# Row statistics of the dense update sent through TensorE as 17 float32 columns instead of three bf16 parts

## The chip, the cores and the metric

The kernel runs on one core of one Trainium2 chip. The metric is the device time of one execution in microseconds. A profiled execution also has a span, from its first to its last instruction, which is what the trace shows.

## What is computed

Two graph layers run over 100,000 nodes with 128 features and 25,000 edges sorted by destination. Each adds its result to `x` and normalises every row.

```python
x = _layernorm(x + _L0_gnn_ref(x, edge_index, 100000, L0_gnn_W), axis=-1)
x = _layernorm(x + _L1_gnn_ref(x, edge_attr_128, edge_weight, src, dst, ...), axis=-1)
# _layernorm: (x - mean) / sqrt(var + 1e-05)
# L0: softmax over the edges of each destination, weighted sum of x[src]
# L1: product over the edges of each destination of message terms,
#     then softplus(node_h @ W3 + b3) - log 2
```

Most nodes receive no edge. For these, both layers reduce to two normalisations of the node's own row with one constant row `c` (from `W3` and `b3`) added between them. This is the dense part, and the change touches it alone. The kernel does not apply the first normalisation to the row. It multiplies everything by the first standard deviation `sigma`, so that the second normalisation is taken of `x - mean + sigma*c`, and that sum is put together in PSUM by TensorE.

## The kernel before

**Dense part.** 98 tiles of 1,024 rows, eight rows to a partition, each tile as 128 x 8 x 128 in `xo`. A tile passes four engines:

- VectorE takes `bn_stats` of the eight rows (`dense_stats`, L507), then seven small operations on 128 x 8 values (`stats_part`, L517 to L529), among them twice the mean and the variance `V`.
- ScalarE (`first_rstd`, L1045 to L1047) makes `rstd` and `sigma` of `V`.
- TensorE (`fill`, L1205 and L1206) writes the raw rows into two PSUM banks with an identity product in float32, 512 columns each, and adds `c` as bf16. ScalarE (`square_sums`, L1038) sums the squares of the eight blocks.
- VectorE (`split_stats`, L665 to L677) writes `sigma` and twice the mean, repeated so that they make 32 columns, as three bf16 parts (96 columns, 99 with three columns of ones). TensorE turns these columns into rows with one bf16 product by an identity (`transpose_stats`, L1211), ScalarE copies the result out of PSUM (`copy_stats`, L1053), and one step later TensorE adds `sigma*c - mean` to both banks with two bf16 products by the constant `rhs_sel` (`add_terms`, L1218).
- ScalarE scales the finished banks into `oo` (`dense_out`, L1061), and SyncE stores them.

**Stages.** A first stage of 49 steps (called A1 here) does one dense tile and the search for one group of 512 edges (VectorE L685, L695, L699, L707; TensorE L1229). Then a short softmax, then a second stage of 49 steps (A2) with one dense tile and one group of weighted sums per step (ScalarE L1092, TensorE L1279 and L1288, VectorE L794 and L802). The last stage (B) works on edges only and has none of the changed lines.

**Order.** Every engine's program is written out by hand, and engines wait for each other's semaphores. In step `i` ScalarE does `dense_out` of tile `i-2` (first bank), `first_rstd` of `i`, `dense_out` of `i-2` (second bank), the second deviation of `i-1` (L1028, L1029), `square_sums` of `i`, `copy_stats` of `i`. TensorE does `fill` of `i`, where each bank waits until ScalarE has emptied it (`o_ready`), `add_terms` of `i-1`, in A2 the transposes L1279, then `transpose_stats` of `i`, then the search products (A1) or the transposes L1288 (A2). SyncE loads tile `i+1` once the slot is free.

Of the kernel before, what the change touches and what calls it, by code (L numbers as in the profile page):

```python
# [4 lines left out]
P = 128  # L5
OCT = 8
# [72 lines left out]
def gnn_kernel(nc, x, src_tiles, dst_tiles, next_tiles, weight_tiles, src_flat, dst_flat, weight_flat, attr,  # L79
# [20 lines left out]
    with ctx:  # L100
        def sb(name, shape, dt=F32):
            return ctx.enter_context(nc.sbuf_tensor(name, shape, dt))
# [4 lines left out]
        def sem2(name):  # L107
# [42 lines left out]
        ones_bf = sb("ones_bf", [P, P], BF16)  # L150
        ident_bf = sb("ident_bf", [P, P], BF16)

        rhs_sel = sb("rhs_sel", [P, OCT, F], BF16)
        blk, kind, kind12, cterm, last3 = (sb(n, [P, k]) for n, k in (("blk", OCT), ("kind", 4), ("kind12", 12),
                                                                          ("cterm", F), ("last3", 1)))
        junk = sb("junk", [P, 4, F])
# [29 lines left out]
        def take2(*free, **kw):  # L186
# [6 lines left out]
            take2(OCT) for _ in range(16))  # L193
        stats = take2(4, OCT)
        rest1, rest2 = take2(4 * OCT), take2(4 * OCT)
        parts = take2(P // 2, dt=BF16)
        statsT = take2(P // 2, dt=BF16)
        srcrow = take2(QE, dt=I32)
# [42 lines left out]
        bn_done, stat_T, stat_copied, d_final = (sem(n) for n in ("bn_done", "stat_T", "stat_copied", "d_final"))  # L241
        c_split = sem("c_split")
        c_var, c_var2, c_r, c_r2, c_found, c_score, c_qsum = (
# [38 lines left out]
        VAR2_OPS, VAR2_AT, SCALE_AT = 5, 4, 5  # L282
        SPLIT_OPS = 5
        SETUP_OPS = 10
        BVAR_OPS, BV_AT = 13, 13
# [198 lines left out]
        def _(dve):  # L484
# [7 lines left out]
            ch.add(v.memset(zero_c[:, :], 0.0))  # L492
            for padded in (dhigh, drest, dfirst, parts[0], parts[1]):
                ch.add(v.memset(padded, 0.0))
            ch.settle()
            assert ch.n == SETUP_OPS
            for s in range(2):
                ch.add(v.memset(parts[s][:, TERMS:TERMS + 3], 1.0))
            var, var2 = Chain(dve, c_var, VAR_OPS), Chain(dve, c_var2, VAR2_OPS)
# [99 lines left out]

            rows_ = ident[:, 0:TERMS]  # L600
            ch.add(v.tensor_reduce(blk[:, :], rows_.rearrange("k (g b) -> k b g", b=OCT), AX.X, ALU.add))
            ch.add(v.tensor_reduce(kind12[:, :], rows_.rearrange("k (g b) -> k g b", b=OCT), AX.X, ALU.add))
            ch.add(v.tensor_copy(ident_bf[:, :], ident[:, :]))
            ch.add(v.memset(ctmp2[:, :], 0.0))
            ch.settle()
            ch.link(v.tensor_reduce(kind[:, :], kind12[:, :].rearrange("k (p c) -> k c p", c=4), AX.X, ALU.add))

            ch.add(v.tensor_reduce(last3[:, :], ident[:, TERMS:TERMS + 3], AX.X, ALU.add))
            ch.add(v.tensor_scalar(cterm[:, :], ones[:, :], kind[:, 3:4], -0.5, ALU.mult, ALU.mult))
            ch.add(v.tensor_tensor(kind[:, 0:3], kind[:, 0:3], ident[:, TERMS:TERMS + 3], ALU.subtract))  # L610
            ch.settle()
            ch.link(v.tensor_scalar(blk[:, :], blk[:, :], last3[:, :], None, ALU.add))
            for k in range(3):
                part, left = rhs_sel[:, k, :], crow if k == 0 else ctmp
                ch.link(v.tensor_copy(part, left[:, :]))
                ch.add(v.scalar_tensor_tensor(ctmp2[:, :], part, ident[:, k:k + 1], ctmp2[:, :],
                                              ALU.mult, ALU.add))
                ch.add(v.scalar_tensor_tensor(cterm[:, :], part, kind[:, k:k + 1], cterm[:, :], ALU.mult, ALU.add))
                ch.link(v.tensor_tensor(ctmp[:, :], left[:, :], part, ALU.subtract))
            ch.link(v.memset(b3sum[:, :], 0.0))  # L620
            for k in range(3):
# [11 lines left out]
            split = Chain(dve, c_split, SPLIT_OPS)  # L633
            cf, cs = Chain(dve, c_found, QUAD), Chain(dve, c_score, QUAD)
# [16 lines left out]
            def second_scale(i, s):  # L651
                dve.wait_ge(c_r2, 2 * i + 2)
                var2.add(v.tensor_tensor(scale[s], rstd[s], rstd2[s], ALU.mult))  # L653
                var2.end()

            def split_stats(i, s, between):

                dve.wait_ge(c_r, 3 * i + 3)
                dve.wait_ge(c_var, VAR_OPS * (i + 1))
                wait_past(dve, stat_T, i - 1)  # L660
                split.begin(i)
                n = 4 * OCT
                a0, a1, a2 = (parts[s][:, k * n:(k + 1) * n] for k in range(3))
                whole = stats[s].rearrange("p a b -> p (a b)")
                split.add(v.tensor_copy(a0, whole))  # L665
                between(0)
                split.settle()
                split.add(v.tensor_tensor(rest1[s], whole, a0, ALU.subtract))
                between(1)
                split.settle()  # L670
                split.add(v.tensor_copy(a1, rest1[s]))
                between(2)
                split.settle()
                split.add(v.tensor_tensor(rest2[s], rest1[s], a1, ALU.subtract))
                between(3)
                split.settle()
                split.add(v.tensor_copy(a2, rest2[s]))  # L677
                split.end()

# [30 lines left out]
            def step_a1(i, s, h):  # L710
# [3 lines left out]
                else:  # L714
                    compare_sources(i, s, h)
                split_stats(i, s, lambda n: use_found(k, n + 1) if n < QUAD - 1 and live(k, NO) else None)
                if live(k, NO):
# [90 lines left out]
            def step_a2(i, s, h):  # L808
# [20 lines left out]
                else:  # L829
                    sums(0)  # L830
                    sums(1)
                if live(i, NO):
                    split_stats(i, s, more)
                else:
                    more(0)
                    more(1)
                if live(k, NO):
# [167 lines left out]
        def _(act):  # L1005
# [48 lines left out]

# [135 lines left out]
        def _(pe):  # L1190
# [171 lines left out]
```

## Time and profile before

| what | value |
|---|---|
| median of 3 runs | 1270.79 us (1269.43 to 1277.31) |
| profiled execution, own time | 1271.13 us |
| its span | 1269.3 us |
| busy: VectorE / ScalarE | 90% / 84% of the span |
| busy: GpSimd / TensorE | 63% / 57% |
| mean granted TensorE clock | 0.836 of full |

The span has four parts, as the activity of the engines shows: setup up to about 34 us, A1 up to about 342 us, the softmax up to about 365 us, A2 up to about 705 us, and B up to the end. A busy share over the whole span mixes these, so each stage has to be read from its own rows.

### The profile page before, as it was taken

The page shows a single profiled execution, that of the slowest core. Times are in us where ns is not written, and L with a number is a line of the kernel's source. Part 1 is how long each engine was busy: PE and PEld are TensorE (multiplying, and loading weights), DVE is VectorE, ACT ScalarE, POOL GpSimd, SP SyncE. Part 2 cuts the span into 40 slices and gives each one's busy share as a digit, 9 for nine tenths or more (in the row PEclk, how much of TensorE's full clock was granted, in tenths as well). Part 3 has the DMA queues.
Part 4 walks back from the last instruction along what each step waited for, and adds up shares of the span by engine and source line. Part 5 has one row for each costly group of instructions (what it writes and reads, how often), then busy time and mean ns, then how long its engine had stood idle before and what let it go on. Part 6 is the DMA issues. An engine that isn't in the chain of part 4 may idle for free.

```text
span 1269.3 us, 23562 instructions
## 1 busy us (share of the span) xinstructions
PE 727.8 (57%) x2885; PEld 368.6 (29%) x2915; DVE 1143.2 (90%) x5751; ACT 1069.2 (84%) x4173; POOL 803.8 (63%) x788
## 2 busy tenths in 40 slices
PE   0766677666456666666666255655555555555551
PEld 0333333333222332322322032322333232232330
DVE  6999999999868888888887399999999999999993
ACT  1788888899569999999999378888888889988883
POOL 6777677760005555555555667777777777777634
PEclk9999999999869999999999567667676766768675
DMA  4688888887338878878787433343444444444420
GB/s 136 197 258 257 257 254 258 257 265 221 126 134 266 277 261 273 263 275 273 263 275 240 142 100 112 116 116 119 123 124 124 127 127 125 127 127 128 127 80 30
DMA packets 162495, 233.59 MB, mean 184 GB/s; under 512 B 22551, under 2 KB 102942, under 8 KB 162422
## 3 DMA queue, kind: packets, MB, share of 16 engines
q1 hardware_dynamic: 137334, 194.15, 47.2%
q0 software_dynamic: 25088, 38.81, 11.7%
q14 instruction: 69, 0.57, 0.1%
q8 instruction: 4, 0.07, 0.0%
HBM read 168.40 MB, written 77.09 MB: 193 GB/s over the span
## 4 chain that ended last, share of the span: by engine, by line
POOL 27%; ACT 21%; issue 19%; DVE 17%; DMA 7%; PE 6%; ACTq 1%; SPq 1%; DVEq 0%; POOLq 0%
POOL out_dram L474 15%; POOL gathered L435 12%; ACT work L1061 9%; DMA work<-in_x 6%; ACT ajunk L1038 6%; DVE work L507 4%; PE bank L1205 4%; ACT work L1092 2%; DVE junk L707 2%; DVE junk L695 2%; DVE work L685 1%; ACT work L1045 1%; PE bank L1206 1%; ACT work L1029 1%; ACT work L1028 1%
## 5 line engine op out<-in xcount | busy, mean ns | idle before, releaser
L435 POOL DMA_INDIRECT work<-in_x,xd_idx x196 | 195.5, 997 | 231.3 <-DVE work L802 184.4
L1205 PE MATMUL bank<-work,ident 128*128 128x512 f32 x392 | 235.2, 684 | 172.7 <-ACT work L1061 159.0
L435 POOL DMA_INDIRECT gathered<-node_rows,row_idx x196 | 213.0, 1087 | 68.2 <-issue 68.2
L474 POOL DMA_INDIRECT out_dram<-work,out_idx x196 | 194.2, 991 | 90.0 <-issue 57.3
L435 POOL DMA_INDIRECT gathered<-in_x,src_i x196 | 200.9, 1025 | 67.5 <-issue 60.9
L1038 ACT ACTIVATE ajunk<-bank 128x128 f32<-128x128 f32 x784 | 204.8, 290 | 29.4 <-ACT work L1029 15.5
L1061 ACT ACTIVATE work<-bank,work 128x128 f32<-128x128 f32 x784 | 223.9, 380 | 1.1 <-DVE work L653 0.4
L1303 PE MATMUL bank<-work,w2s 128*128 128x512 f32 x98 | 100.3, 1127 | 215.0 <-DVE work L956 215.0
L507 DVE BATCH_NORM_STATS2 work<-work 128x6 f32<-128x128 f32 x784 | 169.5, 278 | 12.0 <-DMA work<-in_x 10.9
L1038 ACT ACTIVATION_READ_ACCUMULATOR ajunk<-bank 128x1 f32 x784 | 173.4, 221 | 0.0
L1205 PEld LDWEIGHTS bank<-work,ident 128*128 128x128 f32 x392 | 63.7, 201 | 254.9 <-ACT work L1061 162.6
L1121 ACT ACTIVATE work<-work,ones 128x512 f32<-128x512 f32 x147 | 105.8, 720 | 1.7
L1307 PE MATMUL bank<-work,w1s 128*128 128x512 f32 x98 | 92.2, 1045 | 18.2 <-ACT work L1170 18.2
L1119 ACT ACTIVATE work<-work 128x512 f32<-128x512 f32 x147 | 91.6, 623 | 1.7
L1303 PEld LDWEIGHTS bank<-work,w2s 128*128 128x128 f32 x98 | 24.1, 305 | 227.9 <-DVE work L956 128.4
L1314 PEld LDWEIGHTS bank<-w3s,work 128*128 128x128 f32 x392 | 74.3, 264 | 35.2 <-issue 31.7
L1177 ACT ACTIVATE work<-work 128x128 f32<-128x128 f32 x196 | 80.1, 479 | 2.2 <-DVE work L991 2.2
L1092 ACT ACTIVATE work<-gathered,bw 128x128 f32 (+1 forms) x196 | 63.7, 422 | 9.0 <-DVEq L782 8.8
L1314 PE MATMUL bank<-w3s,work 128*128 128x128 f32 x392 | 69.9, 338 | 0.5 <-issue 0.4
L802 DVE SCALAR_TENSOR_TENSOR work<-bank,rden,work 128x128 f32<-128x128 f32 x196 | 67.4, 346 | 1.8 <-PE bank L1288 0.8
L1206 PE MATMUL bank<-c,ones_bf 128*128 128x512 bf16 x169 | 67.6, 400 | 0.0
L945 DVE BATCH_NORM_STATS2 work<-gathered 128x6 f32<-128x128 f32 x196 | 54.0, 276 | 13.6 <-DMA gathered<-node_rows,row_idx 13.6
(208 smaller groups left out, 2085.8 us busy)
## 6 DMA issues: line engine op xcount, KB each, us to landing
work<-in_x SPq DMA_DIRECT2D x98, 512.0 KB
out_dram<-work SPq DMA_DIRECT2D x97, 512.0 KB
work<-in_src_flat SPq DMA_DIRECT2D x49, 256.0 KB, 5.4
work<-decay_flat SPq DMA_DIRECT2D x49, 256.0 KB
node_rows<-work SPq DMA_DIRECT2D x49, 256.0 KB
work<-in_weight_flat SPq DMA_DIRECT2D x49, 256.0 KB, 4.0
work<-cont_flat SPq DMA_DIRECT2D x49, 256.0 KB, 3.9
work<-in_attr SPq DMA_DIRECT2D x48, 256.0 KB, 2.9
```

The source lines that it names most:

```text
L435: nc.gpsimd.indirect_dma_start(dst, None, table, bass.IndirectOffsetOnAxis(ap=idx[:, t:t + 1], axis=0), bounds_check=bound, oob_is_err=Fal ...
L474: nc.gpsimd.indirect_dma_start(out, bass.IndirectOffsetOnAxis(ap=out_idx[:, t:t + 1], axis=0), o[s][:, j, :], None, bounds_check=last_node ...
L507: ins = v.bn_stats(st[s][:, j, :], xo[s][:, j, :])
L1038: qs_c.add(a(ajunk[:, j % 2, :], D[s][j // QUAD][:, (j % QUAD) * P:(j % QUAD + 1) * P], ACT.Square, accum_out=qsum[s][:, j:j + 1]))
L1061: ins = a(oo[s][:, j, :], D[s][b][:, (j % QUAD) * P:(j % QUAD + 1) * P], ACT.Copy, scale=scale[s][:, j:j + 1])
L1092: ins = a(bx[s][:, j, :], G[:, t, :], ACT.Copy, scale=bw[:, t])
L1119: chain.add(a(l, l, ACT.Exp, scale=-1.0))
L1121: chain.add(a(l, l, ACT.Ln, bias=one))
L1205: mm(D[s][b][:, :], ident[:, :], xo[s][:, QUAD * b:QUAD * (b + 1), :], start=True, stop=False)
L1303: mm(Z2[qs][:, :], w2[:, :], h1, start=True, stop=True).then_inc(z2_done, 1)
L1307: mm(Z1[s][:, :], w1[:, :], e0, start=True, stop=True).then_inc(z1_done, 1)
L1314: ins = mm(Z3[qs][:, j * P:(j + 1) * P], prod[qs][:, j * P:(j + 1) * P], w3[:, :], start=False, stop=(j == QUAD - 1))
```

## The change

The statistics are no longer split. `stats` holds 17 float32 columns that matter: eight of `sigma`, eight of twice the mean, one of ones. TensorE transposes these 17 columns as they are, in float32, and `add_terms` multiplies the 17 x 128 result by a float32 `rhs_sel` of 17 rows. The constants are built by other setup operations. `split_stats` goes away, and what was interleaved with its five operations is issued in the same order without them. `transpose_stats` now waits for the statistics themselves, and `stats_part` gets a wait for the transpose of the tile that used the same slot.

```diff
-    TERMS = 3 * 4 * OCT
+    TERMS = 2 * OCT + 1
-        rhs_sel = sb("rhs_sel", [P, OCT, F], BF16)
+        rhs_sel = sb("rhs_sel", [TERMS, OCT, F])
...
-                twice_mean = stats[s][:, 3, :]
+                twice_mean = stats[s][:, OCT:2 * OCT]
+                wait_past(dve, stat_T, i - 1)
...
+            ch.add(v.tensor_scalar(cterm[:, :], crow[0:TERMS, :], ident[0:TERMS, 2 * OCT:TERMS], -1.0, ALU.mult, ALU.mult))
+            ch.add(v.tensor_scalar(halves[:, :], ident[0:TERMS, OCT:2 * OCT], -0.5, None, ALU.mult))
...
+            for j in range(OCT):
+                ch.add(v.scalar_tensor_tensor(rhs_sel[:, j, :], crow[0:TERMS, :], ident[0:TERMS, j:j + 1], cterm[:, :],
+                                              ALU.mult, ALU.add))
             ch.settle()
+            for j in range(OCT):
+                ch.add(v.scalar_tensor_tensor(rhs_sel[:, j, :], ones[0:TERMS, :], halves[:, j:j + 1], rhs_sel[:, j, :],
+                                              ALU.mult, ALU.add))
...
-                ch.add(v.scalar_tensor_tensor(cterm[:, :], part, kind[:, k:k + 1], cterm[:, :], ALU.mult, ALU.add))
...
-            ch.link(v.tensor_tensor(rhs_sel[:, :, :], blk[:, :].unsqueeze(2).to_broadcast([P, OCT, F]),
-                                    cterm[:, :].unsqueeze(1).to_broadcast([P, OCT, F]), ALU.mult))
...
-            def split_stats(i, s, between):
-
-                dve.wait_ge(c_r, 3 * i + 3)
-                dve.wait_ge(c_var, VAR_OPS * (i + 1))
-                wait_past(dve, stat_T, i - 1)
...
-                split.add(v.tensor_copy(a0, whole))
...
-                split.add(v.tensor_tensor(rest1[s], whole, a0, ALU.subtract))
...
-                split.add(v.tensor_copy(a1, rest1[s]))
...
-                split.add(v.tensor_tensor(rest2[s], rest1[s], a1, ALU.subtract))
...
-                split.add(v.tensor_copy(a2, rest2[s]))
...
-                r_c.add(a(stats[s][:, 0:3, :], lnv[s].unsqueeze(1).to_broadcast([P, 3, OCT]), ACT.Exp, scale=0.5))
+                r_c.add(a(stats[s][:, 0:OCT], lnv[s], ACT.Exp, scale=0.5))
...
-                a(statsT[s], psT[:, 0:P], ACT.Copy).then_inc(stat_copied, 1)
+                a(statsT[s], psT[0:TERMS, 0:P], ACT.Copy).then_inc(stat_copied, 1)
...
             def transpose_stats(i, s):
-                pe.wait_ge(c_split, SPLIT_OPS * (i + 1))
+                pe.wait_ge(c_r, 3 * i + 3)
+                pe.wait_ge(c_var, VAR_OPS * (i + 1))
                 wait_past(pe, stat_copied, i)
-                mm(psT[:, 0:P], parts[s], ident_bf[:, :], start=True, stop=True).then_inc(stat_T, 1)
+                nc.tensor.transpose(psT[0:TERMS, 0:P], stats[s][:, 0:TERMS], ident[:, :]).then_inc(stat_T, 1)
...
-                    ins = mm(D[s][b][:, :], statsT[s], rhs_sel[:, QUAD * b:QUAD * (b + 1), :], start=False, stop=True,
+                    ins = mm(D[s][b][:, :], statsT[s], rhs_sel[0:TERMS, QUAD * b:QUAD * (b + 1), :], start=False, stop=True,
```

VectorE's program in one step of A1, from the first use of the search result to the first `bn_stats` (`bank` is PSUM, `work` the shared working memory). Before:

```order
L695 SCALAR_TENSOR_TENSOR junk,hit<-bank,src_code,iota 128x128
L649 TENSOR_TENSOR work<-work 128x8
L665 CAST work<-work 128x32
L695 SCALAR_TENSOR_TENSOR junk,hit<-bank,src_code,iota 128x128
L699 COPY tile<-bank 128x2
L668 TENSOR_TENSOR work<-work 128x32
L695 SCALAR_TENSOR_TENSOR junk,hit<-bank,src_code,iota 128x128
L671 CAST work<-work 128x32
L695 SCALAR_TENSOR_TENSOR junk,hit<-bank,src_code,iota 128x128
L699 COPY tile<-bank 128x2
L674 TENSOR_TENSOR work<-work 128x32
L677 CAST work<-work 128x32
```

The same place of VectorE's program now:

```order
L662 SCALAR_TENSOR_TENSOR junk,hit<-bank,src_code,iota 128x128
L640 TENSOR_TENSOR work<-work 128x8
L662 SCALAR_TENSOR_TENSOR junk,hit<-bank,src_code,iota 128x128
L666 COPY tile<-bank 128x2
L662 SCALAR_TENSOR_TENSOR junk,hit<-bank,src_code,iota 128x128 x2
L666 COPY tile<-bank 128x2
L644 TENSOR_TENSOR work<-work 128x8
```

The five operations of the split are gone and nothing else has changed places (L644 was L653).

TensorE's program in one step of A2, before:

```order
L1205 MATMUL bank<-work,ident 128x512
L1206 MATMUL bank<-c,ones_bf 128x512
L1205 MATMUL bank<-work,ident 128x512
L1206 MATMUL bank<-c,ones_bf 128x512
L1218 MATMUL bank<-rhs_sel,work 128x512 x2
L1279 MATMUL bank<-ident,work 128x128 x4
L1211 MATMUL bank<-ident_bf,work 128x128
L1288 MATMUL bank<-ident,work 128x128 x4
```

The same step of TensorE now:

```order
L1171 MATMUL bank<-work,ident 128x512
L1172 MATMUL bank<-c,ones_bf 128x512
L1171 MATMUL bank<-work,ident 128x512
L1172 MATMUL bank<-c,ones_bf 128x512
L1185 MATMUL bank<-rhs_sel,work 128x512 x2
L1246 MATMUL bank<-ident,work 128x128 x4
L1178 MATMUL bank<-ident,work 17x128
L1255 MATMUL bank<-ident,work 128x128 x4
```

No place has changed on TensorE. `add_terms` (L1185, L1218 before) still has two products of 512 columns and still stands ahead of the transpose of the statistics (L1178, L1211 before), which now writes 17 partitions.

## Rows read from the trace of the kernel before

**Rows 1.** The page's first part: busy time, share of the span, instructions.

```profile
PE 727.8 (57%) x2885; PEld 368.6 (29%) x2915; DVE 1143.2 (90%) x5751; ACT 1069.2 (84%) x4173; POOL 803.8 (63%) x788
```

**Rows 2.** Windows, A1 and A2: length, busy PE, PEld, DVE, ACT, POOL, granted clock, DMA.

```profile
34.00:342.00 308.00, 213.04 (x1201) 102.86 (x1225) 300.56 (x2206) 268.50 (x1452) 186.42 (x182) 0.96 0.79 242
365.00:705.00 340.00, 211.89 (x823) 99.01 (x824) 277.42 (x1435) 317.47 (x1652) 187.82 (x189) 0.96 0.78 261
```

**Rows 3.** Source line L1053, once per tile: in A1, then in A2.

```profile
L1053 ACT ACTIVATE work<-bank x49: 293/328/331, 40.3 to 336.3; 128x128 bf16<-128x128 f32 x49
L1053 ACT ACTIVATE work<-bank x49: 278/327/330, 365.4 to 694.3; 128x128 bf16<-128x128 f32 x49
```

**Rows 4.** Timeline of one A1 step, ScalarE and TensorE: start, length, instruction.

```profile
306.27 0.33 ACT L1053 ACTIVATE work<-bank 128x128 bf16<-128x128 f32 x1
312.26 0.33 ACT L1053 ACTIVATE work<-bank 128x128 bf16<-128x128 f32 x1
...
309.52 1.12 PE L1205 MATMUL bank<-work,ident 128*128 128x512 f32 x2 [0.60 <-ACT work L1061]
310.49 0.38 PE L1206 MATMUL bank<-c,ones_bf 128*128 128x512 bf16 x1
310.70 0.59 PE L1218 MATMUL bank<-rhs_sel,work 128*128 128x512 bf16 x2
311.13 0.22 PE L1211 MATMUL bank<-ident_bf,work 128*128 128x128 bf16 x1
```

**Rows 5.** Timeline of the same step, VectorE, end of the split.

```profile
310.62 0.18 DVE L674 TENSOR_TENSOR work<-work 128x32 f32<-128x32 f32 x1
310.83 0.18 DVE L677 CAST work<-work 128x32 bf16<-128x32 f32 x1
310.93 0.16 DVE L653 TENSOR_TENSOR work<-work 128x8 f32<-128x8 f32 x1
```

**Rows 6.** The chain that ended last, 299 to 311 us: shares by line.

```profile
by line: DVE work L507 25.9%; DVE junk L695 16.2%; DVE junk L707 13.3%; DVE work L685 9.1%; issue 8.1%; DVE work L653 4.0%; DVE work L643 2.6%; DVE tile L699 2.4%; DVE work L646 2.2%; DVE work L674 1.8%; DVE work L668 1.7%; DVE work L671 1.
```

**Rows 7.** Timeline of one A2 step, ScalarE and TensorE.

```profile
659.92 0.33 ACT L1053 ACTIVATE work<-bank 128x128 bf16<-128x128 f32 x1
666.63 0.33 ACT L1053 ACTIVATE work<-bank 128x128 bf16<-128x128 f32 x1
...
664.05 1.12 PE L1205 MATMUL bank<-work,ident 128*128 128x512 f32 x2 [0.17 <-ACT work L1061]
665.23 0.59 PE L1218 MATMUL bank<-rhs_sel,work 128*128 128x512 bf16 x2
665.66 0.60 PE L1279 MATMUL bank<-ident,work 128*128 128x128 f32 x4
666.10 0.22 PE L1211 MATMUL bank<-ident_bf,work 128*128 128x128 bf16 x1
```

**Rows 8.** Waits in A2: VectorE's first split operation, us in total, times, longest.

```profile
DVE work L665 <- ACT work L1047: 40.4, 47, 2.5
```

**Rows 9.** Groups by form on PE in setup: busy, mean ns; 128 and 1 partitions.

```profile
L1194 PE MATMUL bank<-w3s,ones 128*128 128x128 f32 x2 | 0.8, 502 | 16.4 <-DMA b3all<-in_b 16.4
L1195 PE MATMUL bank<-b3row,ones 1*128 1x128 f32 x2 | 0.8, 497 | 0.0
```

**Rows 10.** Groups by form on PE over the span: the float32 transposes.

```profile
L1279 PE MATMUL bank<-ident,work 128*128 128x128 f32 x196 | 29.5, 273 | 0.0
```

**Rows 11.** Timeline in B: a float32 product after a long idle time.

```profile
902.81 2.07 PE L1303 MATMUL bank<-work,w2s 128*128 128x512 f32 x2 [4.53 <-DVE work L956]
```

**Rows 12.** Timeline of VectorE's setup.

```profile
24.30 0.32 DVE L601 TENSOR_REDUCE blk<-ident 128x8 f32<-128x96 f32 x1
...
26.39 0.35 DVE L616 SCALAR_TENSOR_TENSOR ctmp<-rhs_sel,ident,ctmp 128x128 f32<-128x128 bf16 x1
26.66 0.35 DVE L618 SCALAR_TENSOR_TENSOR cterm<-rhs_sel,kind,cterm 128x128 f32<-128x128 bf16 x1
...
33.29 1.23 DVE L628 TENSOR_TENSOR rhs_sel<-blk,cterm 128x1024 bf16<-128x1024 f32 x1
```

More of the change, by code:

```diff
@@ L150, in gnn_kernel @@
         ones_bf = sb("ones_bf", [P, P], BF16)
-        ident_bf = sb("ident_bf", [P, P], BF16)
-        rhs_sel = sb("rhs_sel", [P, OCT, F], BF16)
-        blk, kind, kind12, cterm, last3 = (sb(n, [P, k]) for n, k in (("blk", OCT), ("kind", 4), ("kind12", 12),
-                                                                          ("cterm", F), ("last3", 1)))
+        rhs_sel = sb("rhs_sel", [TERMS, OCT, F])
+        cterm = sb("cterm", [TERMS, F])
+        halves = sb("halves", [TERMS, OCT])
         junk = sb("junk", [P, 4, F])
@@ L193, in gnn_kernel @@
             take2(OCT) for _ in range(16))
[L194 to L197, printed above, removed]
+        stats = take2(3 * OCT)
+        statsT = take2(P, parts=TERMS)
         srcrow = take2(QE, dt=I32)
@@ L241, in gnn_kernel @@
         bn_done, stat_T, stat_copied, d_final = (sem(n) for n in ("bn_done", "stat_T", "stat_copied", "d_final"))
-        c_split = sem("c_split")
         c_var, c_var2, c_r, c_r2, c_found, c_score, c_qsum = (
@@ L282, in gnn_kernel @@
         VAR2_OPS, VAR2_AT, SCALE_AT = 5, 4, 5
-        SPLIT_OPS = 5
-        SETUP_OPS = 10
+        SETUP_OPS = 8
         BVAR_OPS, BV_AT = 13, 13
@@ L492, in _ @@
             ch.add(v.memset(zero_c[:, :], 0.0))
-            for padded in (dhigh, drest, dfirst, parts[0], parts[1]):
+            for padded in (dhigh, drest, dfirst):
                 ch.add(v.memset(padded, 0.0))
@@ L497, in _ @@
             for s in range(2):
-                ch.add(v.memset(parts[s][:, TERMS:TERMS + 3], 1.0))
+                ch.add(v.memset(stats[s][:, 2 * OCT:3 * OCT], 1.0))
             var, var2 = Chain(dve, c_var, VAR_OPS), Chain(dve, c_var2, VAR2_OPS)
@@ L598, in _ @@
             ch.link(v.tensor_scalar(cneg2[:, :], cneg2[:, :], -1.0, None, ALU.mult))
[L600 to L603, printed above, removed]
+            ch.add(v.tensor_scalar(cterm[:, :], crow[0:TERMS, :], ident[0:TERMS, 2 * OCT:TERMS], -1.0, ALU.mult, ALU.mult))
@@ L604, in _ @@
+            ch.add(v.tensor_scalar(halves[:, :], ident[0:TERMS, OCT:2 * OCT], -0.5, None, ALU.mult))
             ch.add(v.memset(ctmp2[:, :], 0.0))
             ch.settle()
[L606 to L610, printed above, removed]
+            for j in range(OCT):
+                ch.add(v.scalar_tensor_tensor(rhs_sel[:, j, :], crow[0:TERMS, :], ident[0:TERMS, j:j + 1], cterm[:, :],
+                                              ALU.mult, ALU.add))
@@ L611, in _ @@
             ch.settle()
-            ch.link(v.tensor_scalar(blk[:, :], blk[:, :], last3[:, :], None, ALU.add))
+            for j in range(OCT):
+                ch.add(v.scalar_tensor_tensor(rhs_sel[:, j, :], ones[0:TERMS, :], halves[:, j:j + 1], rhs_sel[:, j, :],
+                                              ALU.mult, ALU.add))
+            ch.settle()
             for k in range(3):
-                part, left = rhs_sel[:, k, :], crow if k == 0 else ctmp
-                ch.link(v.tensor_copy(part, left[:, :]))
-                ch.add(v.scalar_tensor_tensor(ctmp2[:, :], part, ident[:, k:k + 1], ctmp2[:, :],
+                part, left = b3part, crow if k == 0 else ctmp
+                ch.link(v.tensor_copy(part[:, :], left[:, :]))
+                ch.add(v.scalar_tensor_tensor(ctmp2[:, :], part[:, :], ident[:, k:k + 1], ctmp2[:, :],
@@ L617, in _ @@
                                               ALU.mult, ALU.add))
-                ch.add(v.scalar_tensor_tensor(cterm[:, :], part, kind[:, k:k + 1], cterm[:, :], ALU.mult, ALU.add))
-                ch.link(v.tensor_tensor(ctmp[:, :], left[:, :], part, ALU.subtract))
+                ch.link(v.tensor_tensor(ctmp[:, :], left[:, :], part[:, :], ALU.subtract))
             ch.link(v.memset(b3sum[:, :], 0.0))
@@ L627, in _ @@
             ch.link(v.tensor_copy(c3[:, :, :], ctmp2[:, :].unsqueeze(1).to_broadcast([P, QUAD, F])))
-            ch.link(v.tensor_tensor(rhs_sel[:, :, :], blk[:, :].unsqueeze(2).to_broadcast([P, OCT, F]),
-                                    cterm[:, :].unsqueeze(1).to_broadcast([P, OCT, F]), ALU.mult))
             v.sem_inc(const_ready, 1)
-            split = Chain(dve, c_split, SPLIT_OPS)
             cf, cs = Chain(dve, c_found, QUAD), Chain(dve, c_score, QUAD)
@@ L654, in second_scale @@
                 var2.end()
-            def split_stats(i, s, between):
-                dve.wait_ge(c_r, 3 * i + 3)
-                dve.wait_ge(c_var, VAR_OPS * (i + 1))
-                wait_past(dve, stat_T, i - 1)
[L661 to L664, printed above, removed]
-                split.add(v.tensor_copy(a0, whole))
-                between(0)
-                split.settle()
-                split.add(v.tensor_tensor(rest1[s], whole, a0, ALU.subtract))
-                between(1)
-                split.settle()
-                split.add(v.tensor_copy(a1, rest1[s]))
-                between(2)
-                split.settle()
-                split.add(v.tensor_tensor(rest2[s], rest1[s], a1, ALU.subtract))
-                between(3)
-                split.settle()
-                split.add(v.tensor_copy(a2, rest2[s]))
-                split.end()
             def compare_sources(q, s, h):
@@ L715, in step_a1 @@
                     compare_sources(i, s, h)
-                split_stats(i, s, lambda n: use_found(k, n + 1) if n < QUAD - 1 and live(k, NO) else None)
+                if live(k, NO):
+                    for j in range(1, QUAD):
+                        use_found(k, j)
                 if live(k, NO):
@@ L831, in step_a2 @@
                     sums(1)
[L832 to L836, printed above, removed]
+                for n in range(4):
+                    more(n)
                 if live(k, NO):
```

## The prediction

> **What bounds the kernel now.** The page's first part shows VectorE busy 90% of the span and TensorE 57% [rows 1]. That suggests that work taken from VectorE is gained and that TensorE can take it. The windows by stage say that this can hold in A1 alone: VectorE is busy 300.56 of 308 us there, but in A2 ScalarE is the full engine (317.47 of 340 us) and VectorE is not (277.42) [rows 2]. Stage B has none of the changed lines. The chain of waits agrees for A1, where late steps run through VectorE alone [rows 6]. In A2 VectorE waits at the head of the split for ScalarE, 40.4 us in 47 waits [rows 8]. So the five operations fill idle time there.
>
> Steps are counted by `copy_stats` (L1053, once per tile). In A1 it starts from 40.3 to 336.3 us, 48 intervals of 6.17 us. In A2 it starts from 365.4 to 694.3 us, 48 of 6.85 us [rows 3].
>
> The wait that matters is not a large one before. It is a loop between ScalarE and TensorE: `copy_stats` of tile i, then `dense_out` on ScalarE, which empties the second bank; TensorE fills this bank, runs `add_terms`, then the transpose of the next statistics, and that releases the next `copy_stats`. Before, the loop has slack. In A1 the transpose ends at 311.35 and the next `copy_stats` starts at 312.26, 0.9 us later and one late step of 5.99 us after the one at 306.27 [rows 4]. In A2 the transpose ends at 666.32 and `copy_stats` starts at 666.63: 0.3 us [rows 7].
>
> **The change, part by part.**
>
> *VectorE, the split goes.* L674 to L677 is 0.21 us start to start, L677 to L653 0.10 [rows 5]. I take 0.10 for each of the other three, so 0.6 us a step. In A1 this leaves 5.99 - 0.6 = 5.4 us of VectorE. In A2 it removes nothing from the path.
>
> *TensorE, `add_terms` in float32.* The float32 product of 512 columns (L1205, shown as two records) starts at 309.52, and the bf16 product behind it at 310.49: 0.97 us, with its weight load ahead of it exposed. The bf16 product of the same size takes 310.70 - 310.49 = 0.21 us start to start [rows 4]. Behind other products the load should hide, and I take 4 x 0.215 = 0.86 us. Two of them take 1.72 us in place of 0.43. The bounds are 0.43 (no dearer than bf16) and 2 x 0.97 = 1.94. That only 17 of 128 partitions are used should not help: in setup a float32 product over one partition takes 497 ns and one over 128 takes 502 [rows 9]. I take the upper part of the bracket for this reason.
>
> *The transpose.* A float32 transpose record lasts 273 ns [rows 10], the bf16 one 0.22 us [rows 4]. TensorE's wait for the split becomes a wait for ScalarE's `sigma`, which L1047 makes ahead of the `dense_out` that releases the fill, so it is ready long before. With the hand-over to ScalarE, which I put at 0.10 us (an estimate from VectorE's hand-over to TensorE: L677 ends at 311.01, L1211 starts at 311.13 [rows 4, 5]), `copy_stats` can start 0.38 us after the transpose starts.
>
> *The loop in A1 now.* `copy_stats` to the second fill: 309.52 - 306.27 = 3.25. Fill to `add_terms`: 310.70 - 309.52 = 1.18. `add_terms`: 1.72. Transpose and hand-over: 0.38. Sum 6.53 us. This is above VectorE's 5.4, so the step is 6.53, and late loads, which lengthened some early steps before, fall into VectorE's new idle time. With 48 x (6.53 - 6.17) A1 grows by 17 us.
>
> *The loop in A2 now.* `copy_stats` to the second fill: 664.05 - 659.92 = 4.13; I take 4.20, since ScalarE's queue now runs empty at the wait. Fill to `add_terms` 1.18, `add_terms` 1.72, the four transposes 666.10 - 665.66 = 0.44, transpose and hand-over 0.38. Sum 7.92 us [rows 7]. Some steps before were longer by a slow clock (the average 6.85 against 666.63 - 659.92 = 6.71); I keep 0.08 of that, for 8.0 us. 48 x (8.0 - 6.85) = 55 us.
>
> *Waits and queues.* `stats_part` now waits for the transpose of tile i-1. VectorE reaches it only after the second deviation of that tile, which ScalarE makes after it has copied that transpose, so it costs nothing. The search products in A1 stand behind `add_terms` and start 1.3 us later; VectorE needs them before its own wait for ScalarE's next L1029, and has over 1 us left. SyncE's loads wait for the fill, which is ahead of the dearer products. ScalarE's L1047 writes 8 in place of 24 columns: nothing. POOL's gathers wait for VectorE's L802, which comes no later.
>
> *Setup.* L601 to L612 take some 1.8 us from 24.30, the three L618 0.27 each, L628 about 1.3 [rows 12]: 3.9 us go. There come 16 operations like L616 (26.66 - 26.39 = 0.27 each) and two small ones, 4.7 us. Net +1. The stage edges add about 1, since the last steps carry the same loop.
>
> Sum: 17 + 55 + 2 = +74 us on the profiled execution's 1271.1 us (span 1269.3), which stands 0.3 above the median 1270.8. Allowing 2 us for overlap at the edges, I forecast **1343 us**.
>
> **A rule weighed.** The rows put VectorE first by busy time, and the loop above puts ScalarE's turn through TensorE first. The Trainium skill (Perfetto Trace Analysis, Identifying the Most-Contended Engine) tells to optimise the engine with the highest occupancy first. By that rule the result would be the first rival's upper end, a gain; by the loop it is a loss.
>
> **Rivals.**
>
> 1. *VectorE's relief is kept, TensorE's cost is hidden (faster).* Place: `add_terms`. It decides where the two products cost less than 0.43 + 0.9 us, the slack in A1. At bf16's price A1 goes from 6.17 to some 5.8 (between VectorE's 5.4 and the 5.99 of now, as ScalarE is nearly full: 268.50 of 308 [rows 2]): -18 us, 1253. If all 49 x 0.6 us came back it would be 1242. Against it: rows 9. Chance 0.07.
> 2. *The products cost half.* At 0.86 us for both the A1 loop is 5.7, so the same 5.8 holds, and A2 7.14: -18 + 14 = -4, near 1267. Chance 0.05.
> 3. *The clock falls as well.* TensorE now has one long idle stretch in each A2 step, from the last transposes until ScalarE has emptied the first bank; of the 4.2 us from `copy_stats` to the second fill I estimate over 2. After 4.53 us idle in B the float32 product takes 2.07 us, not 1.12 [rows 11, 7]. At the half clock the TensorE part of the loop, 1.18 + 1.72 + 0.44, doubles: +3.3 us a step. If a third of the A2 steps are hit, +53 us, near 1396. Against it: A2 ran at 0.96 with less work [rows 2]. Chance 0.08. The Trainium skill (TensorE: Matmul & The Clock Gate, Part 4: PE-mode transpose) says that transposes do not count as busy in the same way; no row here separates that.
> 4. *The change does not do what it says.* The order of TensorE's and VectorE's programs shows it as written, so it gets no chance of its own.
>
> **How the numbers follow.** The forecast case has 0.80. Its own range: low with A1 at 6.35, A2 at 7.8 and no edges, +9 + 46 = 1326; high with the load exposed (+0.22), a slower hand-over and more slow clock, A1 6.75, A2 8.2, edges 4, +28 + 65 + 4 = 1368. I stretch the low end to 1318 for an A1 that hides more. The rivals lie outside and hold the 0.2 left out. A measurement of this kernel tells about 1%, 13 us, from no change. Faster: 0.07 with rival 1; same: 0.05 with rival 2; slower: 0.80 + 0.08 = 0.88.
>
> **What would show it.** In the new trace: two records per float32 product of `add_terms` and 0.86 us from one product to the next; ScalarE idle before `copy_stats`, released by the transpose, in nearly every step; VectorE idle over 1 us a step in A1; steps of 6.5 and 8.0 us; B unchanged. If `add_terms` takes under 1.3 us, or ScalarE does not wait at `copy_stats`, the forecast is wrong and the sign with it.

## The result, and the profile after

The changed kernel takes 1472.3 us (median of 4 runs, 1468.25 to 1478.43) against 1272.6 us (median of 4 runs of the kernel before): ratio 1.157 (95% interval 1.151 to 1.163). Its profiled execution took 1478.43 us, span 1476.7. The forecast was 1343 (1318 to 1368): the sign was right, the size far off.

The page's first part, and of its second part the granted clock in 40 slices:

```profile
PE 993.4 (67%) x3111; PEld 459.0 (31%) x3111; DVE 1100.8 (75%) x5265; ACT 1074.1 (73%) x4173; POOL 802.0 (54%) x788
...
PEclk9998989898666666666666665676767676868675
```

VectorE fell from 90% to 75%, and TensorE's granted clock is between 0.6 and 0.7 of full through all of A2, where it was above 0.9 before. The windows of A1 and A2 (length, busy PE, PEld, DVE, ACT, POOL, granted clock, DMA share, GB/s), to be read against [rows 2]:

```profile
36.00:380.00 344.00, 306.70 (x1309) 134.31 (x1310) 275.77 (x1945) 263.20 (x1452) 183.52 (x181) 0.89 0.70 216
411.00:899.00 488.00, 375.92 (x902) 156.43 (x901) 250.32 (x1173) 321.94 (x1629) 187.20 (x188) 0.67 0.55 177
```

The source line of `copy_stats` (L1019 now) in A1, then in A2, each with its idle time behind, against [rows 3]:

```profile
L1019 ACT ACTIVATE work<-bank x49: 249/266/267, 40.9 to 379.9; 17x128 f32<-17x128 f32 x49
...
  PE bank L1178: 45.8, 47
...
L1019 ACT ACTIVATE work<-bank x49: 266/266/267, 411.3 to 901.4; 17x128 f32<-17x128 f32 x49
...
  PE bank L1178: 83.5, 49
```

So ScalarE now stands at `copy_stats` in 96 of 98 steps. An A1 step takes 339.0/48 = 7.06 us (6.17 before), an A2 step 490.1/48 = 10.21 (6.85 before). That is +43 and +161 us. The stretch between the stages grew by 2, setup by 0.6, and B is as before (575.3 us from the last `copy_stats` to the end, 575.0 before). These make the 207 us between the spans (1476.7 and 1269.3).

TensorE in A1, one step at the full clock and the start of the next (timeline: start, length, instruction, idle time before it):

```profile
109.38 1.12 PE L1171 MATMUL bank<-work,ident 128*128 128x512 f32 x2
110.35 0.38 PE L1172 MATMUL bank<-c,ones_bf 128*128 128x512 bf16 x1
110.66 1.98 PE L1185 MATMUL bank<-rhs_sel,work 17*128 17x512 f32 x4
112.56 0.28 PE L1178 MATMUL bank<-ident,work 128*17 128x128 f32 x1
112.69 1.07 PE L1196 MATMUL bank<-work 128*128 128x129 f16 x16
114.66 1.22 PE L1171 MATMUL bank<-work,ident 128*128 128x512 f32 x1 [0.90 <-ACT work L1027]
...
119.22 3.78 PE L1185 MATMUL bank<-rhs_sel,work 17*128 17x512 f32 x4
```

`add_terms` (L1185) takes 1.90 us up to the transpose, 0.43 before [rows 4]. Then, at 114 us, the clock halves, and the next `add_terms` takes 3.7 us. Windows of 1 us on TensorE (busy, granted clock, DMA share, GB/s) around it:

```profile
112.90:113.90 1.00, 0.86 (x16) 1.00 1.06 109
113.90:114.90 1.00, 0.24 (x1) 0.58 0.78 254
114.90:115.90 1.00, 1.00 (x2) 0.50 0.99 404
...
125.90:126.90 1.00, 1.00 (x3) 0.50 0.26 66
126.90:127.90 1.00, 1.00 (x3) 0.59 0.71 266
```

The clock fell beside an idle stretch of only 0.90 us. In the kernel before, an idle stretch of 1.45 us stood in a step of A1 without a fall:

```profile
121.48 1.13 PE L1205 MATMUL bank<-work,ident 128*128 128x512 f32 x2 [1.45 <-ACT work L1061]
```

In the changed kernel the clock stayed at the lower level for over 13 us, in which TensorE was idle only at the start, for these 0.90 us. The idle stretch of my third rival, which stands in A2, does not explain this.

In A2 the clock halves and recovers once in each step. It falls in the idle stretch behind the last transposes, stays at half while TensorE fills both banks, and is full again for about a third of the step. From 601 us on, and the product that ends the idle stretch:

```profile
601.00:602.00 1.00, 1.00 (x3) 0.50 0.90 259
602.00:603.00 1.00, 1.00 (x3) 0.92 0.59 172
...
604.00:605.00 1.00, 1.00 (x9) 1.00 0.97 377
...
606.00:607.00 1.00, 0.00 (x0) 0.50 0.00 0
...
607.30 1.19 PE L1171 MATMUL bank<-work,ident 128*128 128x512 f32 x1 [2.25 <-ACT work L1027]
```

### The profile page after: what moved, and what is told of

Same layout as the page of the kernel before. It is cut to its first block, busy times and chain, and to the rows that moved or that the text cites. A ratio compares the mean times of both kernels' runs of the same rounds, so it can differ in the third digit from the quotient of the medians.

```text
span 1476.7 us, 23583 instructions
## 1 busy us (share of the span) xinstructions
PE 993.4 (67%) x3111; PEld 459.0 (31%) x3111; DVE 1100.8 (75%) x5265; ACT 1074.1 (73%) x4173; POOL 802.0 (54%) x788
## 4 chain that ended last, share of the span: by engine, by line
PE 38%; POOL 23%; issue 16%; ACT 12%; DVE 6%; DMA 2%; ACTq 1%; SPq 0%; DVEq 0%; POOLq 0%
PE bank L1171 17%; POOL out_dram L469 13%; PE bank L1185 12%; POOL gathered L430 10%; ACT work L1027 8%; PE bank L1172 4%; ACT work L1058 2%; PE bank L1246 2%; DMA work<-in_x 1%; DVE work L502 1%; PE bank L1178 1%; PE bank L1196 1%; DVE junk L674 1%; ACTq L1058 1%; DMA gathered<-node_rows,row_idx 0%
## 5 line engine op out<-in xcount | busy, mean ns | idle before, releaser
L1171 PE MATMUL bank<-work,ident 128*128 128x512 f32 x392 | 321.8, 916 | 167.1 <-ACT work L1027 150.1
L1027 ACT ACTIVATE work<-bank,work 128x128 f32<-128x128 f32 x784 | 218.9, 358 | 7.5 <-issue 3.7
L1185 PE MATMUL bank<-rhs_sel,work 17*128 17x512 f32 x392 | 216.1, 672 | 0.0
L502 DVE BATCH_NORM_STATS2 work<-work 128x6 f32<-128x128 f32 x784 | 165.0, 278 | 15.9 <-DMA work<-in_x 15.5
L1171 PEld LDWEIGHTS bank<-work,ident 128*128 128x128 f32 x392 | 94.9, 276 | 259.7 <-ACT work L1027 153.8
L1004 ACT ACTIVATION_READ_ACCUMULATOR ajunk<-bank 128x1 f32 x784 | 166.6, 213 | 0.0
L1185 PEld LDWEIGHTS bank<-rhs_sel,work 17*128 17x128 f32 x392 | 76.9, 220 | 147.1 <-ACT ajunk L1004 83.6
L644 DVE TENSOR_TENSOR work<-work 128x8 f32<-128x8 f32 x98 | 16.7, 170 | 140.8 <-ACT work L995 140.6
L1019 ACT ACTIVATE work<-bank 17x128 f32<-17x128 f32 x98 | 26.0, 266 | 129.3 <-PE bank L1178 129.3
L1172 PE MATMUL bank<-c,ones_bf 128*128 128x512 bf16 x196 | 103.4, 528 | 0.0
```

What stands on the lines that cost most here:

```text
L502: ins = v.bn_stats(st[s][:, j, :], xo[s][:, j, :])
L1004: qs_c.add(a(ajunk[:, j % 2, :], D[s][j // QUAD][:, (j % QUAD) * P:(j % QUAD + 1) * P], ACT.Square, accum_out=qsum[s][:, j:j + 1]))
L1027: ins = a(oo[s][:, j, :], D[s][b][:, (j % QUAD) * P:(j % QUAD + 1) * P], ACT.Copy, scale=scale[s][:, j:j + 1])
L1171: mm(D[s][b][:, :], ident[:, :], xo[s][:, QUAD * b:QUAD * (b + 1), :], start=True, stop=False)
L1172: mm(D[s][b][:, :], ones_bf[:, :], c3[:, :, :], start=False, stop=True).then_inc(d_filled[b], 1)
L1185: ins = mm(D[s][b][:, :], statsT[s], rhs_sel[0:TERMS, QUAD * b:QUAD * (b + 1), :], start=False, stop=True, skip_group_check=True)
```

## The experiments

Ratios are against the kernel before, timed on the same chip (median 1267.6 to 1268.9 us, and 1272.6 for the changed kernel). The times are medians, and runs without a ratio were timed once. Steps and clocks are those of the profiled execution: a step is the stretch from the first to the last `copy_stats` of a stage, over 48.

| run | us | ratio (95%) | A1 step, clock | A2 step, clock |
|---|---|---|---|---|
| before | 1268.7 | 1 | 6.17, 0.97 | 6.85, 0.97 |
| changed | 1472.3 | 1.157 | 7.06, 0.89 | 10.21, 0.67 |
| rows128 | 1357.1 | 1.070 (1.066 to 1.074) | 6.26, 1.00 | 8.54, 0.90 |
| rows96 | 1360.1 | | 6.28, 1.00 | 8.56, 0.90 |
| rows64 | 1452.8 | | 6.55, 1.00 | 10.22, 0.72 |
| idle_filled | 1386.0 | | 7.07, 0.89 | 8.25, 0.99 |
| rows128_idle | 1329.1 | | 6.28, 1.00 | 7.91, 1.00 |
| bf16_17 | 1295.1 | 1.021 (1.018 to 1.025) | 6.08, 0.95 | 7.35, 0.88 |
| bf16_128 | 1264.8 | 0.998 (0.996 to 1.000) | 6.04, 0.96 | 6.82, 0.96 |
| nosplit | 1265.2 | 0.997 (0.995 to 1.000) | 6.07, 0.97 | 6.85, 0.96 |
| nosplit_nostore | 1248.3 | | 5.67, 0.99 | 6.91, 0.95 |
| keep_clock | 1262.2 | 0.996 (0.995 to 0.997) | 6.11, 1.00 | 6.71, 1.00 |
| bf16_128_keep | 1257.1 | 0.990 (0.989 to 0.992) | 6.05, 0.99 | 6.70, 0.99 |

**rows128: the same products over 128 partitions.**

```diff
-        rhs_sel = sb("rhs_sel", [TERMS, OCT, F])
+        rhs_sel = sb("rhs_sel", [P, OCT, F])
-        statsT = take2(P, parts=TERMS)
+        statsT = take2(P)
...
-            for padded in (dhigh, drest, dfirst):
+            for padded in (dhigh, drest, dfirst, statsT[0], statsT[1], rhs_sel[:, :, :]):
...
-                    ins = mm(D[s][b][:, :], statsT[s], rhs_sel[0:TERMS, QUAD * b:QUAD * (b + 1), :], start=False, stop=True,
+                    ins = mm(D[s][b][:, :], statsT[s], rhs_sel[:, QUAD * b:QUAD * (b + 1), :], start=False, stop=True,
```

Three more operations in setup set the added partitions to zero, and they stay zero.

> The changed kernel with add_terms over 128 partitions: statsT and rhs_sel are zero beyond their 17 rows, so the result is the same and each product has the same 512 float32 columns. Only the number of partitions that the four records per step read changes. Theory R (a product over 17 partitions does not hold the TensorE clock as a product over 128 does): granted clock back to 0.95 or more in both stages, A1 steps of 6.4 to 6.6 us, A2 steps of 7.9 to 8.1 us, total 1335 to 1350 us. Theory I (what lets the clock fall is the one idle stretch of 2.2 to 2.5 us in each A2 step): A1 may mend, A2 stays near 10.2 us a step at a clock of 0.66, total 1450 to 1478 us.

115 us come back. The total, 1357.1 us, lies 7 above theory R's range. In A1 the full clock is back as theory R says, with steps of 6.26 us, under its 6.4 to 6.6. A2 mends in part (clock 0.90, not 0.95): its steps alternate between 7.75 and 9.32 us. Windows of A1 and A2, then two steps of A2, short and long, on TensorE:

```profile
36.00:341.00 305.00, 262.51 (x1304) 128.10 (x1305) 271.95 (x1940) 261.65 (x1451) 185.37 (x181) 1.00 0.76 244
...
369.00:787.00 418.00, 296.58 (x924) 138.59 (x922) 257.94 (x1192) 324.79 (x1651) 187.15 (x188) 0.90 0.65 211
```

```profile
603.57 1.10 PE L1171 MATMUL bank<-work,ident 128*128 128x512 f32 x2 [2.25 <-ACT work L1027]
...
606.21 1.88 PE L1185 MATMUL bank<-rhs_sel,work 128*128 128x512 f32 x4
607.93 0.60 PE L1246 MATMUL bank<-ident,work 128*128 128x128 f32 x4
...
611.53 1.41 PE L1171 MATMUL bank<-work,ident 128*128 128x512 f32 x2 [2.46 <-ACT work L1027]
...
613.17 2.00 PE L1171 MATMUL bank<-work,ident 128*128 128x512 f32 x2
```

The long step follows an idle stretch of 2.46 us, the short one 2.25. In the long step the clock is at half soon after this stretch (0.50 from 613 to 615 us). `add_terms` takes 607.93 - 606.21 = 1.72 us, the price in the prediction.

**idle_filled: products over 17 partitions, A2's idle stretch filled.**

```diff
                     ins.then_inc(r_T, 1)
+                    for _ in range(8):
+                        mm(psX[qs][:, :], ones_bf[:, :], c3[:, :, :], start=True, stop=True)
```

> The changed kernel, products over 17 partitions kept, with eight bf16 products of 512 columns over 128 partitions written into a free PSUM bank behind the last transposes of each A2 step, where TensorE is idle for 2.2 to 2.5 us. Nothing reads them. Theory I: A2 falls to about 8.0 us a step, A1 stays at 6.98, total near 1370 us. Theory R in its strict form (the 17-partition products alone pull the clock down, whatever stands beside them): A2 stays above 9.5 us a step; if only the total of full-partition work in a step counts, A2 mends here too, and rows128 decides between this and theory I.

A2 mends (0.99, 8.25 us), A1 does not (0.89, 7.07). The total, 1386.0 us, is 16 above what theory I gave, since A1 stays at 7.07 and not 6.98, and A2 comes to 8.25 and not 8.0. Windows of A1 and A2:

```profile
36.00:380.00 344.00, 306.29 (x1303) 133.67 (x1304) 274.28 (x1945) 263.62 (x1451) 184.54 (x181) 0.89 0.69 216
412.00:807.00 395.00, 355.62 (x1279) 150.51 (x1280) 252.03 (x1175) 317.78 (x1631) 187.71 (x188) 0.99 0.67 218
```

So the products over 17 partitions do not pull the clock down whatever stands beside them. The strict form of theory R falls. In A1 filling A2 could do nothing, and there rows128 is the cure. In A2 filling the idle stretch takes 1.96 us off a step, and full partitions alone take 1.67 off (rows128).

**rows128_idle: both.**

> add_terms over 128 partitions and the eight unread bf16 products in A2's idle stretch, together. In rows128 A1 ran at the full clock and A2's steps alternated between 7.75 us and 9.32 us, the long ones with the half clock after the idle stretch. Theory: the idle stretch is the second, separate cause in A2, and with both removed every A2 step takes 7.7 to 8.1 us, the clock of A2 is 0.98 or more, and the total is 1357 - 48 x 0.6 = 1328 us (1318 to 1340). Rival: the two cures do the same thing and do not add up: 1350 to 1360 us.

1329.1 us, as the theory of two causes says. Both stages run at the full clock:

```profile
36.00:343.00 307.00, 258.33 (x1286) 128.58 (x1310) 273.31 (x1945) 263.34 (x1451) 182.92 (x181) 1.00 0.77 242
...
371.00:759.00 388.00, 344.68 (x1287) 162.79 (x1312) 257.04 (x1191) 322.27 (x1651) 187.20 (x188) 1.00 0.70 227
```

**rows64 and rows96: how many partitions.** As rows128, with `rhs_sel[0:64, ...]` and `statsT[s][0:64]`, or 96.

> The changed kernel with add_terms over 64 partitions instead of 17 or 128, the added ones zero. If the clock follows the number of partitions by degrees, the total lies between: 1380 to 1430 us, A1 near 6.4 to 6.8 and A2 near 9 to 10 us a step. If 64 is as good as 128: 1350 to 1365 us. If anything below 128 counts like 17: 1460 to 1480 us.

> add_terms over 96 partitions. At 64 partitions A1 was as with 128 (clock 1.00), A2 was not (clock 0.72, 10.2 us a step against 8.5). If A2 follows the number by degrees, it is near 9 us a step and the total 1380 to 1430 us; if 96 is as good as 128, 1350 to 1362 us; if only 128 helps in A2, 1440 to 1455 us.

96 is as good as 128, the second case of its expectation. 64 gives the full clock in A1 and almost nothing in A2 (1452.8 us, in none of the three ranges named). So it goes neither by even degrees nor by one step for both stages. Windows of A1 and A2 with 64:

```profile
36.00:355.00 319.00, 271.71 (x1278) 119.63 (x1302) 274.05 (x1943) 261.24 (x1451) 183.29 (x181) 1.00 0.74 233
384.00:882.00 498.00, 384.81 (x917) 157.83 (x920) 258.07 (x1191) 327.25 (x1651) 187.20 (x188) 0.72 0.55 176
```

A1 with 64 partitions is also the nearest neighbour of A1 with 17. `add_terms` is equally long in both (1.91 us), the steps at the full clock are the same (6.39 and 6.82 us in turn), and TensorE has the same idle stretch in every second step. With 17 the clock falls beside it, with 64 it never does:

```profile
112.81 1.13 PE L1171 MATMUL bank<-work,ident 128*128 128x512 f32 x2 [0.89 <-ACT work L1027]
```

So in A1 neither the idle stretch nor the length of the products tells the two kernels apart, and the number of partitions that the products read does. The step of 6.55 us also gives a second price: at the full clock 64 partitions cost 0.27 us more than 96 or 128.

**bf16_17 and bf16_128: is it the float32 length?** `rhs_sel` and `statsT` in bf16, over 17 partitions and over 128.

```diff
-        rhs_sel = sb("rhs_sel", [TERMS, OCT, F])
+        rhs_sel = sb("rhs_sel", [TERMS, OCT, F], BF16)
-        statsT = take2(P, parts=TERMS)
+        statsT = take2(P // 2, parts=TERMS, dt=BF16)
```

> The changed kernel with rhs_sel and the copied rows in bf16, so the 17-row products are bf16 and short; sigma, mean and c are rounded to bf16 once, so the result is coarser. The split on VectorE stays away. If the float32 length is what lengthens the loop between ScalarE and TensorE, the loop is 6.53 - 1.29 = 5.2 us in A1 and 6.6 in A2, shorter than ScalarE's own work, so A1 runs at 5.7 to 5.9 and A2 at 6.8 to 6.9, total 1248 to 1262 us. If 17 partitions alone pull the clock down even when short, the granted clock of A1 and A2 is below the 0.96 of before and the total is 1262 to 1290 us.

> The fourth corner: bf16 products as in bf16_17 (coarser sums), over 128 partitions as in rows128. If the partitions set the clock whatever the length, the time falls from 1295 us to that of nosplit, 1260 to 1272 us, with the granted clock of A2 back at 0.96. If the 1295 us of bf16_17 came from something else in the new way of sending the statistics (the transpose over 17 columns, the new waits), this stays at 1285 us or more.

The second branch of the first expectation came true in kind, with a total 5 us above its range: even short products over 17 partitions cost, mostly in A2 (7.35 us a step at 0.88). With 128 partitions this cost is gone. Not all of it is the clock: the A2 steps that keep the full clock take 6.72 and 7.02 us in turn over 17 partitions, 6.61 and 6.78 over 128, which makes some 8 of the 30 us (an estimate from these steps). The four corners give the account: from bf16_128 (1264.8), 17 partitions add 30 us with bf16, float32 adds 92 us over 128 partitions, and both together add 207. So 85 us are neither's alone. My reading, which no run takes apart, is that the float32 products make the stretch over few partitions longer (1.90 us in place of 0.53), and that the slow clock then stretches a loop that has become the bound. bf16_128 also has the float32 transpose over 17 columns, and is no slower than nosplit, which has the transpose of before (1264.8 against 1265.2 us), so this transpose costs nothing that shows.

**nosplit and nosplit_nostore: what VectorE's relief is worth.** nosplit leaves the five split operations out of the kernel before, and the transpose then waits for the statistics themselves, as in the changed kernel. The second also cuts the stores of A1.

```diff
             def split_stats(i, s, between):
...
+                for n in range(4):
+                    between(n)
...
-                pe.wait_ge(c_split, SPLIT_OPS * (i + 1))
+                pe.wait_ge(c_r, 3 * i + 3)
+                pe.wait_ge(c_var, VAR_OPS * (i + 1))
@@ nosplit_nostore, A1
-                    store_dense(k, s, h)
+                    sp.wait_ge(o_ready[1], k + 1)
+                    rows_ = out[bass.ds(k * OROWS, OROWS), :].rearrange("(p j) f -> p j f", j=OCT)
+                    sp.dma_start(rows_[0:8], oo[s][0:8]).then_inc(o_stored[s], 16)
```

> The kernel before without the five operations of the split: the bf16 parts stay at their constant start values, so sigma*c and the mean are left out of the result. Everything else stays, TensorE's products included. It measures what VectorE's relief alone is worth. My theory: A1 goes from 6.17 to about 5.8 us a step, where ScalarE binds, A2 stays at 6.85, total 1253 us (1248 to 1259). Rival: A1 takes the whole 0.6 us a step, 1242 us. Rival: the relief is worth nothing, 1271 us.

> nosplit (sigma*c and the mean left out of the result) with the stores of A1 cut to 8 of 128 partitions, so that most of the dense output of A1 is left out as well. In nosplit VectorE waited 17.8 us for x between 100 and 330 us, in the kernel before 1.8 us. Theory L (with the split gone, the loads of x bind A1, and they are slow since stores and gathers share the DMA engines): A1 goes from 6.07 to 5.6 to 5.75 us a step, total 1240 to 1252 us. Rival S (ScalarE's own work binds A1 near 6.0 us a step): A1 stays within 0.1 us, total 1258 to 1264 us.

The relief is worth 0.26% (0.05 to 0.46), some 3 us, not the 18 I had, and none of the three figures of the expectation: A1 goes to 6.07 us a step, not 5.8. The waits of VectorE between 100 and 330 us (us in total, times, longest), nosplit and then the kernel before:

```profile
DVE work L506 <- DMA work<-in_x: 17.8, 28, 2.0
```

```profile
DVE work L507 <- DMA work<-in_x: 1.8, 6, 0.5
```

The time saved on VectorE turns into waits for the loads of x. With the stores of A1 cut, most of these waits go. Between 100 and 300 us:

```profile
DVE work L508 <- DMA work<-in_x: 2.7, 9, 0.6
```

The DMA share in A1 falls from 0.81 to 0.64, and the step is 5.67 us, so theory L holds: in nosplit the loads bound A1, and the stores slowed them. That sharing the DMA engines is what slowed them, and not another effect of the stores, is argued and not shown. VectorE is then busy again for 267.8 of the 276 us from 36 to 312 us and ScalarE for 258.9. So 5.67 us is near what VectorE needs for itself, and ScalarE needs no more than that in A1, less than the 5.8 that I had given it.

**keep_clock and bf16_128_keep: unread products for the clock.** In the kernel before, then in bf16_128:

```diff
                 find(i, s, 1)
+                for _ in range(4):
+                    mm(psR[:, :], ones_bf[:, :], c3[:, :, :], start=True, stop=True)
...
+                    wait_past(pe, u_ready, q)
+                    for _ in range(4):
+                        mm(psR[:, :], ones_bf[:, :], c3[:, :, :], start=True, stop=True)
                     pe.wait_ge(scan_done, q + 1)
-                    wait_past(pe, u_ready, q)
...
                     ins.then_inc(r_T, 1)
+                    for _ in range(3):
+                        mm(psX[qs][:, :], ones_bf[:, :], c3[:, :, :], start=True, stop=True)
```

> The kernel before, exact as it is, with unread bf16 products of 512 columns over 128 partitions put where TensorE is idle: four behind the search products of each A1 step, four ahead of the wait for the scan and three behind the last transposes in each A2 step. Theory: in the kernel before, the A2 steps of 7.6 us (six of 48 against 6.75) and part of the A1 steps of about 7 us come from the half clock; they go, A2 6.85 to 6.75, A1 6.17 to 6.10, total 1260 to 1266 us against 1269. Rival: TensorE's added work delays the fills and takes it back: 1268 to 1280 us.

> bf16_128 (no split, one coarse bf16 copy of the statistics, 128 partitions) with the unread products of keep_clock: four behind the search products in A1, four and three in A2. If the two gains add up, 1264.8 - 5 = 1259 to 1260 us. Rival: where VectorE's relief has already turned into waits for the loads of x, the clock's part in A1 is hidden too, and only A2's 0.14 us a step is gained: 1260 to 1264 us, no better than keep_clock.

keep_clock, with the sums exact as before, beats both kernels: 1262.2 us, 0.4% below the kernel before, with the steps and the total near what was expected. bf16_128_keep, with one coarse bf16 copy of the statistics, takes 1257.1 us, 0.96% below the kernel before. The product of the two single ratios would be 0.994, and it came to 0.990 (0.989 to 0.992), so the gains add up, and a little more. Why more stays open: in the profiled executions the added products gain 0.12 us a step in A2 and nothing in A1 (6.04 and 6.05 us).

## Why the prediction was wrong, point by point

- **What bounds A1 and A2, and the loop:** right. ScalarE waits for the transpose in 96 of 98 steps, and in rows128_idle, where the clock is full, the terms of the loop add up to the step.
- **`add_terms`, 1.72 us:** right over 128 partitions (1.72). Over 17 this term was too small: `add_terms` takes 1.90 us, starts 0.31 us after the product ahead, not 0.21, and in A2 the transposes behind it start later too. At the full clock this costs 0.27 us a step in A1 (rows64, 6.55, against rows128_idle, 6.28) and 0.34 in A2 (idle_filled, 8.25, against 7.91), some 29 us in all. "That only 17 of 128 partitions are used should not help" was right, but I did not ask whether it hurts.
- **The other loop terms:** in A1 `copy_stats` to the second fill takes 2.89 or 3.33 us in turn, mean 3.1 (forecast 3.25), and transpose to `copy_stats` 0.31 (forecast 0.38). So over 128 partitions A1 is 6.28 and not 6.53, and A2 7.91 (forecast 8.0), and at the full clock that kernel takes 1329 us, 14 under the forecast. The changed kernel itself, over 17 partitions, would take some 1361 us at the full clock (an estimate: idle_filled with the A1 step of rows64). That is inside the range too, but by two errors that work against each other.
- **VectorE's relief:** the 0.6 us a step is about right (in nosplit VectorE is busy 0.5 us less in each A1 step), and so is "in A2 it removes nothing" (6.85 us a step in both). "Late loads fall into VectorE's new idle time" was right for the loop, but as a price in the first rival it was too high: 3 us and not 18.
- **Waits, queues, B and setup:** right. Setup +0.6 (forecast +1), the edges +2 (forecast +1), B unchanged.
- **The step that failed is the clock.** I kept 0.08 us a step of A2 for it and nothing in A1, and gave the third rival, "the clock falls as well", a chance of 0.08 with a third of the A2 steps hit. All A2 steps were hit, at 1.96 us each (10.21 in the changed kernel, 8.25 in idle_filled, where the clock is 0.99), and A1 lost 0.51 us a step on average (7.06 against the 6.55 of rows64). That is some 119 of the 207 us. The loop at the full clock over 128 partitions makes 58 of the rest (spans of rows128_idle and before), and the longer `add_terms` the 29.
- **What lets the clock fall.** The cause that I named, the longer idle stretch of A2, is real: filling it alone gives 86 us, and 28 us where the partitions are full. I priced it too low. What I had not seen as a cause is the number of partitions that the products read: making it full gives 115 us, and 57 where the stretch is filled, with the 29 us of the longer `add_terms` in both. For A2 either cure gives back most of the clock, so the two causes act together there, and filling gives more (1.96 us a step against 1.67). In A1 making them 64 is enough. Whether filling A1's idle stretches would do as well was not tried. Rows 9 compares lengths of a product over 1 and over 128 partitions, and in such a short stretch a length cannot tell what a repeated product does to the clock.
- **The rule on the fullest engine** (the Trainium skill, Perfetto Trace Analysis, Identifying the Most-Contended Engine) would have given a gain. nosplit shows what relief of the fullest engine was worth here: 0.26%.

Not settled: how 17, 64 and 96 partitions are told apart. All added partitions held zeros, so what the operands contain is not what matters in them. The form in which TensorE takes a short product (at 17 and at 64 it starts later behind a full one, at 96 and 128 it does not) cannot explain A1, where 17 and 64 have the same form and clocks of 0.89 and 1.00. In A2, between 64 and 96, both change at once, and these runs do not separate them. The kernels with 64 and 96 partitions and the two with the A2 stretch filled were timed once each.

## What to carry to other kernels

Before moving work to TensorE, price its clock as well as its columns: count how much of each step it spends idle and how much in products over few partitions, and ask whether the stage has slack for everything at the half clock. A product over few partitions cost no less here, and padding it with zeros to 96 or 128 cost nothing and saved much. Read a near-full engine's slack from the loop that comes next (here the loads of x), not from its busy share.

## What the hardware showed that was not expected

- The granted clock of stages with the same sequence of products and the same operands in effect: A2 0.67 with 17 partitions, 0.72 with 64, 0.90 with 96 and 128; A1 0.89 with 17 and 1.00 from 64 on.
- Before a product TensorE loads one of its operands, the weights. Over few partitions this load takes as long as a full one, but at a change from a product over 128 partitions to one over few it is not hidden. Groups of L1185's weight load between 96 and 112 us (busy, mean ns of one), the changed kernel and rows128:

```profile
L1185 PEld LDWEIGHTS bank<-rhs_sel,work 17*128 17x128 f32 x12 | 2.0, 184 | 3.4 <-ACT ajunk L1004 1.9 <-issue 1.5
```

```profile
L1185 PEld LDWEIGHTS bank<-rhs_sel,work 128*128 128x128 f32 x8 | 1.5, 190 | 1.7 <-issue 1.0 <-ACT ajunk L1004 0.7
```

  The Trainium skill (TensorE: Matmul & The Clock Gate, LDWEIGHTS) says that the load's time goes by the columns and not by the rows; 184 against 190 ns agrees. What differs is where it starts. In the changed kernel the first load of `add_terms` starts at 110.65 us, 0.30 us behind the product ahead of it (L1172 at 110.35). In rows128 both start at 112.03 us:

```profile
110.65 0.29 PEld L1185 LDWEIGHTS bank<-rhs_sel,work 17*128 17x128 f32 x2 [0.64 <-ACT ajunk L1004]
```

```profile
112.03 0.41 PEld L1185 LDWEIGHTS bank<-rhs_sel,work 128*128 128x128 f32 x2 [0.33 <-issue]
```

  From L1172 to the transpose it is 2.22 us with 17 partitions and 1.93 with 128. With 64 partitions, too, `add_terms` takes 1.91 us, with 96 it takes 1.72:

```profile
108.82 1.98 PE L1185 MATMUL bank<-rhs_sel,work 64*128 64x512 f32 x4
110.73 0.28 PE L1178 MATMUL bank<-ident,work 128*17 128x128 f32 x1
```

```profile
105.89 1.88 PE L1185 MATMUL bank<-rhs_sel,work 96*128 96x512 f32 x4
107.61 0.27 PE L1178 MATMUL bank<-ident,work 128*17 128x128 f32 x1
```

- Eight unread products in each A2 step, 1.9 us of TensorE, made the changed kernel 86 us faster (1472.3 to 1386.0 us, the second timed once).
